# Layer norm's inverse root by ScalarE's square root and one correction step, in place of a bit trick with polynomial steps on VectorE

## The edit

One square root for both blocks, and more table loads.

VectorE's steps for each block (add of epsilon, bits, cubic polynomial, Newton) go. In their place ScalarE takes the root r of 4(v + EPS) for both blocks in one activation, while VectorE forms 4(v + EPS) and its reciprocal; then VectorE computes (1 + r·r / (4(v + EPS))) / r in a square, a reciprocal, a product and a last step. ScalarE's tables change with it: Sqrt is loaded at the start and at the end of each attention, Exp at the start of each attention of 16 heads, Gelu at the end of the sublayer ahead of a feed-forward. At the start of the kernel the root comes ahead of the first weight halves.

```diff
-                        if KIND[ph + 1] == FF:
-                            load_table(ACT.Gelu)
                         drain_early(ph, 0)
...
+            def take_root():
+
+                roots[0] += 1
+                act.wait_ge(moments_ready, B * roots[0])
+                act.activation(root[:, :], moments[:, :, 1], ACT.Sqrt, scale=4.0, bias=four_eps[:, :]).then_inc(root_ready, 1)
...
             def layer_end(ph, to_round=()):
-                drain_early(ph, 3)
+                if KIND[ph] == FF:
+                    drain_early(ph, 3)
+                else:
+                    load_table(ACT.Sqrt)
+                    drain_early(ph, 3, (), (0, 2) if KIND[ph] == L1 else (0,))
+                    if not PLACES[ph][3]:
+                        take_root()
                 if ph < LAST:
                     split_x(ph + 1)
                     drain_early(ph, 4, to_round)
+                    if KIND[ph + 1] == FF:
+                        load_table(ACT.Gelu)
                     if KIND[ph] == FF:
                         load_table(ACT.Exp)
...
                 if ph:
                     round_units(base)
+                load_table(ACT.Exp)
...
+            act.wait_ge(ident_ready, 2)
+            load_table(ACT.Sqrt)
+            act.wait_ge(four_eps_ready, 1)
+            take_root()
             for i in range(HALVED):
                 act.wait_ge(half_loaded[i], 16)
                 act.activation(half(WH[:, i, :], i, 0), half(raw[:, i, :], i, 0), ACT.Copy).then_inc(half_hi, 1)
...
-                    done[b] = link(dve.bn_aggr(moments[:, b, :], stats[:, b, :]))
+                    dve.bn_aggr(moments[:, b, :], stats[:, b, :]).then_inc(moments_ready, 1)
+                norms[0] += 1
+                dve.wait_ge(moments_ready, B * norms[0])
+                made = link(dve.tensor_scalar(four_var[:, :], moments[:, :, 1], 4.0, 4 * EPS, ALU.mult, ALU.add))
                 if with_means:
-                    with_means(done)
...
+                    with_means()
+                dve.wait_ge(ln_step, made)
+                link(dve.reciprocal(inverse_var[:, :], four_var[:, :]))
+                dve.wait_ge(root_ready, norms[0])
+                made = link(dve.tensor_tensor(root_square[:, :], root[:, :], root[:, :], ALU.mult))
+                link(dve.reciprocal(inverse_root[:, :], root[:, :]))
+                dve.wait_ge(ln_step, made)
+                made = link(dve.tensor_tensor(square_ratio[:, :], root_square[:, :], inverse_var[:, :], ALU.mult))
+                dve.wait_ge(ln_step, made)
+                return link(dve.scalar_tensor_tensor(last, square_ratio[:, :], 1.0, inverse_root[:, :], ALU.add, ALU.mult))
```

More of the change, by code:

```diff
@@ L69 @@
 V_SCALE = {0: 1.0, 1: 1.0, 3: 1.0, 4: HEAD_SCALE, 5: 1.0, 6: 1.0}
-RSQRT_C1 = -0.5 ** (1 / 3)
-RSQRT_C0 = -abs(0.375 * RSQRT_C1) ** 0.2
-MAGIC = float(0x5F3759DF) + np.log2(abs(RSQRT_C0)) * 2 ** 23 - 2.0 ** 31
 EARLY_K, EARLY_V = {0: 1, 1: 3, 3: 4, 4: 6}, {0: 1, 2: 3, 3: 4, 5: 6}
@@ L333, in build @@
         stats, moments = sb("stats", [P, B, 6]), sb("moments", [P, B, 2])
-        var_eps, half_bits = sb("var_eps", [P, B]), sb("half_bits", [P, B], I32)
-        newton_y, newton_u = sb("newton_y", [P, 3, B]), sb("newton_u", [P, 3, B])
+        four_eps = sb("four_eps", [P, 1])
+        four_var, inverse_var, root, inverse_root, root_square, square_ratio, merge_scale = (
+            sb(n, [P, B]) for n in ("four_var", "inverse_var", "root", "inverse_root", "root_square", "square_ratio", "merge_scale"))
         psG = [ctx.enter_context(nc.psum_tensor(f"psG{i}", [P, 512], F32)) for i in range(2)]
@@ L356, in build @@
         ln_step, z_ready, merged = sem("ln_step"), sem("z_ready"), sem("merged")
+        four_eps_ready, moments_ready, root_ready = sem("four_eps_ready"), sem("moments_ready"), sem("root_ready")
         g_full = sem("g_full")
@@ L509, in _ @@
                                pattern=[[-1, P]], channel_multiplier=1).then_inc(ident_ready, 1)
+            pool.memset(four_eps[:, :], 4 * EPS).then_inc(four_eps_ready, 1)
             def low_parts(step):
@@ L629, in drain_v, with drain_early @@
                                scale=V_SCALE[ph]).then_inc(g_drained["act"], 1)
-            def drain_early(ph, place, to_round=()):
+            roots = [0]
+            def take_root():
+                roots[0] += 1
+                act.wait_ge(moments_ready, B * roots[0])
+                act.activation(root[:, :], moments[:, :, 1], ACT.Sqrt, scale=4.0, bias=four_eps[:, :]).then_inc(root_ready, 1)
+            def drain_early(ph, place, to_round=(), roots_at=()):
                 to_round = list(to_round)
@@ L642, in drain_early @@
                                        ACT.Copy).then_inc(g_drained["act"], 1)
+                    if k in roots_at:
+                        take_root()
                     if to_round and k % 2 == 0:
@@ L734, in _ @@
                 act.activation(half(WH[:, i, :], i, 0), half(raw[:, i, :], i, 0), ACT.Copy).then_inc(half_hi, 1)
-            act.wait_ge(ident_ready, 2)
             act.wait_ge(norms_loaded, 16)
@@ L755, in link @@
                 return links[0]
+            norms = [0]
             def token_moments(of, b_ready, with_means=None, last=rsqrt_psum):
@@ L770, in token_moments @@
[L770 to L798, removed]
@@ L799, in token_moments @@
-                return done
+                    with_means()
[6 more added lines that the diff above has]
+                made = link(dve.tensor_tensor(square_ratio[:, :], root_square[:, :], inverse_var[:, :], ALU.mult))
@@ L806, in norm @@
                 if KIND[ph] != L1:
-                    done = token_moments(X, b_ready)
+                    dve.wait_ge(ln_step, token_moments(X, b_ready))
                     for b in range(B):
-                        dve.wait_ge(ln_step, done[b])
                         normed(Z, X, b).then_inc(z_ready, 1)
@@ L904, in layer_end, with centre @@
                     done = [link(dve.tensor_tensor(psM[:, b, :], psM[:, b, :], X[:, b, :], ALU.add)) for b in range(B)]
-                    def centre(means):
+                    def centre():
                         for b in range(B):
-                            dve.wait_ge(ln_step, means[b])
                             link(dve.scalar_tensor_tensor(psM[:, b, :], psM[:, b, :], moments[:, b, 0:1], rows[:, L1PH, :],
                                                           ALU.subtract, ALU.mult))
-                    done = token_moments(psM, lambda b: dve.wait_ge(ln_step, done[b]), centre, newton_y[:, 2, :])
+                    made = token_moments(psM, lambda b: dve.wait_ge(ln_step, done[b]), centre, merge_scale[:, :])
+                    dve.wait_ge(ln_step, made)
                     for b in range(B):
-                        dve.wait_ge(ln_step, done[b])
-                        dve.scalar_tensor_tensor(X[:, b, :], psM[:, b, :], newton_y[:, 2, b:b + 1], rows[:, LAST + 1, :],
+                        dve.scalar_tensor_tensor(X[:, b, :], psM[:, b, :], merge_scale[:, b:b + 1], rows[:, LAST + 1, :],
                                                  ALU.mult, ALU.add).then_inc(merged, 1)
```

## The program it belongs to

```python
def layernorm(x, g, b):
    m = jnp.mean(x, axis=-1, keepdims=True)
    v = jnp.var(x, axis=-1, keepdims=True)
    return (x - m) * jax.lax.rsqrt(v + EPS) * g + b
...
h = layernorm(x, ln1_g, ln1_b)
x = attention(h, h, a1_Wq, a1_Wk, a1_Wv, a1_Wo, a1_bo) + x
h = layernorm(x, ln2_g, ln2_b)
x = attention(h, context, a2_Wq, a2_Wk, a2_Wv, a2_Wo, a2_bo) + x
h = layernorm(x, ln3_g, ln3_b)
p = h @ ff_Wp + ff_bp
u, gate = jnp.split(p, 2, axis=-1)
ff = u * jax.nn.gelu(gate, approximate=False) @ ff_Wo + ff_bo
return ff + x
```

## Where the time went without the edit

| what | before |
|---|---|
| time, median of 2 runs (lowest to highest) | 303.7 us (303.08 to 304.32) |
| profiled execution: its time, and span of its slowest core | 303.28 us, 301.4 us |
| TensorE busy | 290.8 us (96%) |
| GpSimd busy | 206.5 us (69%) |
| ScalarE busy | 197.1 us (65%) |
| VectorE busy | 178.5 us (59%) |
| chain that ended last, by engine | PE 70%, DVE 11%, POOL 9%, ACT 4%, DMA 3% |

### Its profile

How to read it: one execution, slowest core, us unless ns; L and a number is a source line. 1 busy time by engine, 2 the same in 40 slices (tenths; PEclk the granted TensorE clock), 3 DMA queues, 4 the chain that set the end, 5 groups by cost and what they waited for, 6 DMA issues and landing times.

```text
span 301.4 us, 6489 instructions; the slowest of 8 cores (300.1 to 301.4 us)
## 1 busy us (share of the span) xinstructions
PE 290.8 (96%) x2464; PEld 265.7 (88%) x2464; DVE 178.5 (59%) x459; ACT 197.1 (65%) x559; POOL 206.5 (69%) x119
## 2 busy tenths in 40 slices
PE   7899999999999999999999999999999999999995
PEld 7888789888899998989999788889988878888995
DVE  4665751877636433265545978665466477866533
ACT  2498775688867966754663588946786648891331
POOL 2467699377993998698884057998598926798000
PEclk9999999999999999999999999999999999999999
DMA  5998248960465476568446020469542660000001
GB/s 153 250 314 206 77 112 198 243 166 0 133 197 162 148 214 197 144 145 206 142 144 197 10 70 2 120 179 197 136 138 73 190 160 1 3 2 0 2 0 37
DMA packets 28319, 38.21 MB, mean 127 GB/s; under 512 B 2560, under 2 KB 17920, under 8 KB 28160
## 3 DMA queue, kind: packets, MB, share of 16 engines
q1 hardware_dynamic: 28144, 37.77, 46.4%
q10 hardware_dynamic: 144, 0.02, 0.0%
HBM read 37.52 MB, written 0.26 MB: 125 GB/s over the span
## 4 chain that ended last, share of the span: by engine, by line
PE 70%; DVE 11%; POOL 9%; ACT 4%; DMA 3%; issue 1%; SPq 0%; DVEq 0%; ACTq 0%
PE psG L1063 11%; PE psG L1064 10%; PE psG L1065 10%; POOL WL L516 7%; PE psTM L1063 5%; PE psTM L1065 4%; PE psTM L1064 4%; PE psS L1214 4%; PE psS L1197 3%; PE psTM L1197 3%; DMA raw<-in_L_xattn_a_Wk 3%; PE psS L1229 2%; POOL Pr L523 2%; PE psS L1336 2%; PE psTM L1229 2%; ACT Pr L609 2%
## 5 line engine op out<-in xcount | busy, mean ns | idle before, releaser
L516 POOL TENSOR_TENSOR WL<-raw,WH 128x1024 fp32r<-128x1024 f32 x65 | 154.2, 2395 | 40.8 <-ACT WH L584 40.8
L584 ACT ACTIVATE WH<-raw 128x1024 fp32r<-128x1024 f32 x66 | 68.7, 1073 | 0.1
L1063 PE MATMUL psG<-hTh,WH 128*128 128x256 f32 x192 | 56.5, 295 | 0.4 <-DVE cS L831 0.4
L523 POOL TENSOR_TENSOR Pr<-Pr,rsum 128x512 f32<-128x512 f32 x39 | 41.7, 1069 | 22.0 <-DVE rsum L863 21.7
L1064 PE MATMUL psG<-hTl,WH 128*128 128x256 f32 x192 | 54.2, 282 | 0.0
L1065 PE MATMUL psG<-hTh,WL 128*128 128x256 f32 x192 | 54.2, 282 | 0.0
L609 ACT ACTIVATE Pr<-psS,negmax 128x128 f32<-128x128 f32 x116 | 41.2, 394 | 12.6 <-DVE negmax L847 12.5
L1063 PE MATMUL psTM<-WH,OH 128*128 128x256 f32 x144 | 43.0, 298 | 0.0
L879 DVE TENSOR_SCALAR QK<-psG 128x512 f32<-128x512 f32 (+1 forms) x48 | 26.7, 557 | 25.5 <-PE psG L1065 23.8
L1064 PE MATMUL psTM<-WL,OH 128*128 128x256 f32 x144 | 40.7, 282 | 0.0
L1065 PE MATMUL psTM<-WH,OL 128*128 128x256 f32 x144 | 40.6, 282 | 0.0
(11 more groups left out here) (123 smaller groups left out, 611.8 us busy)
## 6 DMA issues: line engine op xcount, KB each, us to landing
raw<-in_L_xattn_Wq SPq DMA_DIRECT2D x10, 512.0 KB, 5.0
raw<-in_L_xattn_Wo SPq DMA_DIRECT2D x10, 512.0 KB, 4.6
raw<-in_L_xattn_a_Wo SPq DMA_DIRECT2D x4, 512.0 KB, 11.1
raw<-in_L_xattn_Wk SPq DMA_DIRECT2D x8, 256.0 KB, 5.4
raw<-in_L_xattn_Wk SPq DMA_DIRECT2D x16, 128.0 KB, 6.0
raw<-in_L_xattn_ff_Wp SPq DMA_DIRECT2D x8, 256.0 KB, 4.2
raw<-in_L_xattn_Wv SPq DMA_DIRECT2D x8, 256.0 KB, 4.1
raw<-in_L_xattn_Wv SPq DMA_DIRECT2D x16, 128.0 KB, 4.8
```

The source lines that it names most:

```text
L516: pool.tensor_tensor(WL[:, i % SLOTS, part], raw[:, i % RAWS, part], WH[:, i % SLOTS, part].bitcast(F32), ALU.subtract).then_inc(lo_done[" ...
L523: pool.tensor_tensor(p4, p4, rsum[:, s % RING, :].unsqueeze(2).to_broadcast([P, 4, P]), ALU.mult).then_inc(p_ready, 1)
L584: act.activation(WH[:, i % SLOTS, :], raw[:, i % RAWS, :], ACT.Copy).then_inc(hi_done, 1)
L1063: pe.matmul(ps, lh, rh, start=start, stop=False, skip_group_check=True)
```

## Forecast, written ahead of the run

The gain was bounded by TensorE's remaining idle time before it transposes Z: 303.7 - 1.8 (shorter norm) + 1.2 (Gelu's load) + 0.3 (Exp's at the start) = 303.4 us, range 301.2 to 305.6 us.

## On the chip

Run time went up by 2.0%.

The changed kernel is slower: 310.24 us (median of 11 runs, 309.17 to 311.54) against 304.4 us for the kernel before on the same chip, a ratio of 1.020 with a 95% interval of 1.0174 to 1.0227. The range on record ended at 305.6 us. Some runs were slow, with some cores at a lower granted clock (0.90 in two runs of the last experiment); they are left out of every ratio, and of the median of that experiment.

What follows compares the result with a forecast made beforehand.

Steps and rivals of the forecast that it cites:

- The step that failed: Norm chain from aggregate to Z: five steps of 0.26 us and two engine crossings, 1.4 us, 0.7 us less than before.
- The length without waits: Norm from the aggregate to Z: the new chain was estimated at 1.4 us against 2.08 us before.
- The gain of 0.6 us at each of three ends: Ends of sublayers 4, 5 and 6: the shorter chain covers TensorE's idle 0.38, 0.55 and 0.40 us, 1.8 us in all.
- early pieces hide the norm at the other ends: Ends other than 4, 5 and 6: early pieces outlast the norm, so no gain was counted.
- Gelu's load: Ahead of the first feed-forward: ScalarE is not idle before the first Gelu, so Gelu and TensorE are delayed about 1.2 us.
- The other loads: Most 1.28 us loads fall into ScalarE's idle time; Exp's fits the 1.50 us before a cross-attention's first exponential.
- Exp's at the start: Exp load at the kernel's start, among the first weights' rounding: put at 0.3 us.
- The way it could end slower: Five Exp loads and Gelu's first hold TensorE up in full: 7 loads add 9.0 us, 310.9 us; slower by over 2%: 0.05.

Runs made afterwards that it cites:

- the last experiment: Changed kernel with Identity for Sqrt, the table loads of before and small steps on 128x1 with one tensor input: 305.41 us, ratio 1.0031 to the kernel before.
- the run whose last step alone was held: Changed kernel with its early small VectorE steps on 128x1 with one tensor input, the last step still with two: 305.9 us, ratio 1.0054 to the kernel before.

## Afterwards

### Why the prediction was wrong

The forecast was no change that matters, 303.4 us (301.2 to 305.6): a gain of 1.8 us from a shorter norm at the ends of sublayers 4, 5 and 6, against 1.2 us for Gelu's table load and 0.3 us for Exp's at the start. The measured time was 310.24 us.

The main cause is that VectorE's new small steps wait for GpSimd. At the end of sublayer 4, where GpSimd forms low parts of weights without a pause, two steps on two elements a partition lasted 2.16 and 2.27 us in place of about 0.16, each until GpSimd's instruction of that moment ended. TensorE idled 3.69 us there in place of 0.38 us and then ran at 1.2 GHz for 5.6 us. The stages up to and behind this place were 4.3 us longer, of some 6 us in all. That it is the cause was shown by changing only the form of these steps: with all table loads and the ScalarE root kept, but every step except the reciprocals written block by block, with one tensor input and the rest as scalar operands, the kernel took 304.77 us. That is 5.5 us back of the 5.8 us lost; by the ratios to the kernel before, a loss of 2.0% became one of 0.35%.

The Trainium skill has this as a rule, in "SBUF — State Buffer", section "Who interferes with whom": a VectorE instruction with two inputs in SBUF shares a read path with a GpSimd instruction that reads SBUF, and a `tensor_scalar` from SBUF to SBUF can do so in a two-port mode; the later one waits until the other is done. The traces agree for the two-input products (2.16 and 2.27 us beside GpSimd, 0.16 us without), and for the `tensor_scalar` at 128x2 (1.73 us); at 128x1 it was never seen to wait (0.155 us at most).

Point by point:

- **The step that failed** was the price of the new chain at the end of sublayer 4: five steps of 0.26 us each and two crossings, 1.4 us, taken from the durations of the old steps. Those were 128x1 with one tensor input and scalar operands, a form that passes beside GpSimd (0.27 us at most); the new ones are 128x2, partly with two tensor inputs. The chain from the aggregate to Z took 5.38 us there, not 1.4. The form of the instruction was taken for a detail, and what GpSimd did beside it was not looked at.
- **The length without waits was about right**: 1.25 us at the end of sublayer 5, where GpSimd was not at work, against 1.4 us forecast and 2.07 us before the change.
- **The gain of 0.6 us at each of three ends was about right where nothing waits, as far as is shown.** Cut into stages from one sublayer's end to the next, the run with one tensor input in every step was shorter up to the ends of 4, 5 and 6 by 0.67, 0.35 and 0.35 us, together 1.37 us and not 1.8. But its chain from the aggregate to Z took 1.74 us, not 1.25, since its steps go block by block, and TensorE still idled 0.06, 0.21 and 0.07 us there. A shorter chain could give these 0.34 us too, an estimate of 1.7 us in all; no run has the changed kernel's own chain without waits. The same forms made the stage of the masked sublayer 0.51 us longer: from the first aggregate of the two norms at its end to Z it took 5.55 us, against 4.55 us in the changed kernel. In a trace of that form ScalarE's second root there stands on the chain, ahead of an early piece that it has still to drain, but this was not tried apart.
- **That early pieces hide the norm at the other ends was right for a shorter norm, not for a longer one**: a wait of 1.73 us of the new first step, `four_var`, at the end of sublayer 0 pushed the second half of Z past the early pieces there. The four transposes took 0.94 us in place of 0.60 us, and the stage up to the end of sublayer 1 is 0.35 us longer.
- **Gelu's load was right in place and a little small**: 1.50 us against 1.2. In the kernel before with only the table loads added, 305.9 us, that stage is longer by the same 1.50 us.
- **The other loads were right in the steady part**: Exp's and Sqrt's cost no stage behind sublayer 0 anything. Exp's at the start, put at 0.3 us, is not told apart from the cores' spread there (0.24 us longer with only the loads added, where the cores differ by over 1 us).
- **The way it could end slower was the wrong one.** The 310.9 us named for it are close to the measured time by chance: seven loads in full on the path were its reason, and of the loads only Gelu's first cost anything clear, 1.5 us.

### What to carry to other kernels

A VectorE step is priced by its form as well as its size: two tensor inputs in SBUF, or a `tensor_scalar` of two elements from SBUF to SBUF, could wait here until GpSimd's running instruction ended, up to 2.3 us for an instruction of 0.16 us. So before a chain on the path is rewritten, look at what GpSimd does beside it, and keep the small steps on one tensor input with scalar operands. A busy time that stays as it was while the number of instructions falls is a sign of such waits, and TensorE can pay twice when they leave it idle, once for the wait and once in the granted clock behind it: 3.69 us of idle time was followed by 1.2 GHz, while 1.18 us, in the run whose last step alone was held, was not.

### What the runs showed of the hardware that was not expected

- A held VectorE instruction counts as busy in the profile. It has no entry for idle time and no releaser; its duration alone gives it away (0.16 us when free and 2.27 us when held, for the same product).
- Not every two-element step from SBUF to SBUF was held: the two reciprocals, at 128x2, lasted at most 0.17 us beside GpSimd's work, on all eight cores.
- `four_var`, the new first step, began at 283.89 us and the GpSimd instruction beside it at 283.94 us by the records, and still VectorE waited until that one ended. Which of the two recorded starts is first did not tell which of them waited.
- After a table load of 1.28 us the next activation began 0.02 us later (97.89 + 1.28 = 99.17, next at 99.19), and so it was after all fifteen loads on this core. The Trainium skill, "ScalarE: Activation LUTs", section "What ACT_TABLE_LOAD costs", has the same load at about 1.28 us but counts a drain with it, about 2.66 us for a switch; here the measurement decides, and a switch took 1.3 us and the 0.20 us of the dummy activation.
